# Two of three out sums of the second group go to the score banks

**Profiler page.** How to read it: one execution, slowest core, us unless ns; L and a number is a source line. 1 busy time by engine, 2 the same in 40 slices (tenths; PEclk the granted TensorE clock), 3 DMA queues, 4 the chain that set the end, 5 groups by cost and what they waited for, 6 DMA issues and landing times.

```text
span 114.9 us, 3527 instructions
## 1 busy us (share of the span) xinstructions
PE 105.4 (92%) x1381; PEld 94.7 (82%) x1381; DVE 76.8 (67%) x240; ACT 72.3 (63%) x200; POOL 21.3 (19%) x34
## 2 busy tenths in 40 slices
PE   6999899999999999999999999999769899978950
PEld 4688899997799989799988989999768798876920
DVE  0566909276935787159486978986947779988661
ACT  4577584587898776937855378662366466749260
POOL 7004514554057400000592000000000000000000
PEclk9999999999999999999999999999999859999999
DMA  2999999100000000000000000000000000000202
GB/s 73 338 358 409 406 418 409 59 0 6 3 0 6 3 0 6 0 6 0 0 0 6 0 0 6 6 0 0 3 0 6 3 0 6 0 0 0 73 9 77
DMA packets 4123, 7.73 MB, mean 67 GB/s; under 512 B 1292, under 2 KB 2444, under 8 KB 3980
## 3 DMA queue, kind: packets, MB, share of 16 engines
q1 hardware_dynamic: 3740, 7.24, 17.3%
q10 hardware_dynamic: 368, 0.28, 0.8%
HBM read 7.08 MB, written 0.44 MB: 65 GB/s over the span
## 4 chain that ended last, share of the span: by engine, by line
PE 71%; DVE 11%; DMA 5%; issue 4%; ACT 3%; SPq 3%; DVEq 0%
PE proj L928 12%; PE score L1007 8%; PE outp L1052 7%; DMA x_f<-x_t 5%; PE proj L913 5%; PE outp L892 5%; PE trans L1031 4%; PE proj L920 3%; PE proj L917 3%; PE proj L914 3%; PE proj L921 3%; DVE wqk_f L754 2%; PE proj L1077 2%; PE proj L1082 2%; PE proj L1070 2%
## 5 line engine op out<-in xcount | busy, mean ns | idle before, releaser
L540 ACT ACTIVATE pt_t<-trans,image_t 108x216 f32<-108x216 f32 (+1 forms) x42 | 14.6, 425 | 3.7 <-PE trans L1031 3.3
L1007 PE MATMUL score<-k_t,q_t 64*36 64x37 f32 (+1 forms) x416 | 10.5, 196 | 0.0
L1007 PEld LDWEIGHTS score<-k_t,q_t 64*36 64x36 f32 x416 | 9.0, 111 | 1.6 <-issue 1.0
L700 DVE TENSOR_REDUCE mx_t<-score 128x8 f32<-128x296 f32 (+2 forms) x16 | 7.1, 445 | 4.6 <-PE score L1015 4.1
L524 ACT ACTIVATE score<-d_t 128x296 f32<-128x296 f32 (+2 forms) x16 | 6.6, 413 | 5.3 <-DVE d_t L703 5.3
L713 DVE TENSOR_REDUCE sm_t<-score 128x8 f32<-128x288 f32 (+1 forms) x16 | 7.0, 438 | 4.3 <-ACT score L524 4.2
L1077 PE MATMUL proj<-wo_hi,x_hi 128*108 128x192 f32 (+1 forms) x36 | 9.6, 267 | 0.0
L1082 PE MATMUL proj<-wo_hi,x_lo 128*108 128x192 f32 (+1 forms) x36 | 9.3, 258 | 0.0
L1079 PE MATMUL proj<-wo_lo,x_hi 128*108 128x192 f32 (+1 forms) x36 | 9.2, 256 | 0.0
L500 ACT ACTIVATE q_t<-proj 128x288 f32<-128x288 f32 x12 | 5.0, 417 | 6.5 <-PE proj L921 6.3
L561 ACT ACTIVATE ln_ln<-ln_mv,const 108x1 f32<-108x1 f32 (+1 forms) x12 | 3.6, 297 | 8.6 <-DVE ln_mv L742 8.6
(11 more groups left out here) (193 smaller groups left out, 334.2 us busy)
## 6 DMA issues: line engine op xcount, KB each, us to landing
ffn_f<-f_w SPq DMA_DIRECT2D x1, 1088.0 KB, 12.1
wqk_f<-w_qk SPq DMA_DIRECT2D x2, 512.0 KB, 8.0
x_f<-x_t SPq DMA_DIRECT2D x2, 432.0 KB, 6.3
wv_f<-w_v SPq DMA_DIRECT2D x1, 768.0 KB, 7.2
wo_f<-w_out SPq DMA_DIRECT2D x1, 768.0 KB, 9.7
x_f<-x_t SPq DMA_DIRECT2D x2, 288.0 KB, 4.9
tw_f<-tok_w SPq DMA_DIRECT2D x2, 256.0 KB, 4.7
wqk_f<-w_qk SPq DMA_DIRECT2D x2, 256.0 KB, 5.5
```

Of the source, the lines that this page charges most:

```text
L540: nc.scalar.activation(pt_t[:, n % 2, 0:tiles, :, i], trans[0:ROWS, 0:tiles, :, 0:TOK], ACT.Copy, scale=image_t[:, i:i + 1]).then_inc(spli ...
L1007: ins = nc.tensor.matmul(s[64 * h:64 * h + TOK, im, 0:width], q, k_t[rows, n % QK_RING, im, 0:width], start=(kind == "attn" and im == 0), ...
```

**Starting point.**

| | before |
|---|---|
| time, median of 3 runs | 116.01 us (115.96 to 116.57) |
| the profiled execution's own time | 116.7 us |
| its span in the profile | 114.9 us |
| TensorE matmuls busy | 105.4 us (92%), 1381 matmuls |
| VectorE busy | 76.8 us (67%) |
| ScalarE busy | 72.3 us (63%) |
| GpSimd busy | 21.3 us (19%) |
| mean granted TensorE clock | 0.985 |

**Reference program.**

```python
h = _L0_tok_ref(x, Wp, bp)                               # (16, 36, 768) -> (16, 36, 192)
h = _layernorm(h + _L0_attn_ref(h, w_qkv, w_out, b_out))
h = _layernorm(h + _L0_ffn_ref(h, Wqk, bqk, Wv, bv, conv_w, conv_b, glob, pos_bias, Wg1, bg1, Wg2, bg2, Wp, bp))

# inside _L0_attn_ref
out = jnp.einsum('blhw,blwhd->blhd', weights, v_win)
out = out.reshape(b, l, HEADS * HEAD_DIM)
return jnp.einsum('blf,fe->ble', out, w_out) + b_out     # the out sums; h and the normalisation follow
```

**Patch.** For the second group (`g == 1`), the out sums of token tiles 0 and 1 are put into `score[0]` and `score[1]`. They take no bank of the ring. Ahead of each, TensorE waits until the attention entry that used the score bank (10 or 11) is normalised; ahead of the scores of entries 12 and 13 it waits until the tile's normalisation has read the sum. The third tile's sum takes a ring bank as before.

```diff
+        def in_score(key):
+            return key[0] == GROUPS - 1 and key[1] < 2
+
...
-            elif kind == "outa":
+            elif kind == "outa" and not in_score(key):
                 plan("out", key, (tok_s, norms.index(("", *key)) + 1))
...
         def bank(kind, key):
+            if kind == "out" and in_score(key):
+                return score[key[1]]
             return proj[uses[(kind, key)] % 3]
...
                 if n >= 2:
                     pe.wait_ge(normed, n - 1)
+                if kind == "ffn" and g == 0:
+                    pe.wait_ge(tok_s, norms.index(("", GROUPS - 1, n % 2)) + 1)
...
             def project_out(g, t):
                 pe.wait_ge(wo_lo_s, 1)
-                b = take("out", (g, t))
+                if in_score((g, t)):
+                    pe.wait_ge(normed, ENTRY_OF[("attn", g, PAIRS - 2 + t)] + 1)
+                    b = bank("out", (g, t))
+                else:
+                    b = take("out", (g, t))
                 residual(b, g, t, 0)
                 for p in range(PAIRS - 1):
                     add_pair(b, g, t, p)
```

**Forecast.** TensorE was taken to set the pace where the change acts; 116.0 us less about 0.6 us arriving at the turn gave 115.4 us, between 114.3 and 116.0, with 0.55 for faster by over 0.5%.

**Effect.** The edit saved 0.59% of the run time.

The kernel after takes 115.49 us (median of 20 runs, 114.98 to 115.96); the kernel before took 116.09 us in the same comparison (20 runs, 115.78 to 116.77). The ratio is 0.9941, with a 95% interval of 0.9928 to 0.9954: a gain of 0.68 us (0.53 to 0.84), as 116.09 x (1 - ratio) gives it.

A forecast was written before the change was run, and what follows sets the result against it.

The forecast's parts named there:

- The wait goes and nothing new is waited for: Ahead of projection 12, TensorE's 0.61 us idle for the second tile's normalisation goes; the added waits are already met.
- The projection of entry 12 about 0.77 us earlier: On TensorE, projection 12 starts at about 82.46 us in place of 83.23, its q sum ending about 0.77 us sooner.
- 0.59 us of it reach the q copy: ScalarE is in the third tile's deviation until 84.01 us, so the q copy moves only from 84.62 to about 84.03.
- What the turn waits for: The convolution's copy frees the bank the turn takes second; the turn moves from 85.69 to about 85.1 us.
- A vanished clock drop would bring about 1 us more: TensorE at half clock, 91.0 to 94.4 us: full rate needs about 1.7 of 3.4 us, winning about 1 us more (114.4).
- less idle time might make the drop vanish: The half clock from 91.0 to 94.4 us follows a thin stretch; less idle time before it may remove the drop.
- the longer or second drop: Slower side: the shifted thin stretch draws a longer or second clock drop, costing up to 1.7 us (117.1).

The follow-up runs named there:

- the experiments' comparison: The unchanged kernel before, measured again in a comparison of its own as the base for the follow-up ratios: 116.06 us (23 runs).

**Why the prediction was right, and what it mis-sized.**

**The main cause.** Before the change, the projection of the first expert entry (entry 12) took the projection-ring bank that still held the second group's second out sum, and TensorE idled until VectorE had normalised it. With the two sums in the score banks this wait is gone, and the kernel is 0.68 us faster (0.53 to 0.84; medians 116.09 and 115.49 us). With all sums in their new banks and only that wait put back, the kernel took 116.29 us, and TensorE's idle time of 0.61 us ahead of the projection was back. With the second tile's sum alone in a score bank it took 115.19 us, with the first tile's alone 116.23 us. So the second tile's move carries the gain, and the first tile's adds about 0.06 us to it (from the first statistics to the turn to features, `tr`, the transposes of the three normalised tiles: 4.62 us without it and 4.56 us with it, each in one profiled execution).

**The wait goes and nothing new is waited for: right.** The prediction said that TensorE's wait for the second tile's normalisation disappears and that the waits the change adds are met already. The profile before shows 0.61 us of idle time at this place, and the kernel after none. Wherever the projection waits, it starts 0.25 to 0.26 us after the end of the normalisation that holds its bank: the second tile's in the kernel before (82.97 and 83.23 us), with the wait put back and with the first tile's sum alone moved, the first tile's with the second tile's sum alone moved (81.71 and 81.97 us). The new waits, for attention entries 10 and 11 ahead of the sums and for the normalisations ahead of the scores of entries 12 and 13, are met by then: TensorE shows no new idle time at any of them.

**The projection of entry 12 about 0.77 us earlier: right.** It started 0.87 us after the start of the last out sum's last matmul before, and 0.09 us after it now: 0.78 us.

**0.59 us of it reach the q copy: the mechanism right, the size too small.** The q copy is ScalarE's copy of the q sum of entry 12 out of PSUM. ScalarE is held by the third tile's deviation (`ln_rs`), and not all of the gain arrives, as forecast. But the prediction let the copy begin 0.02 us after the end of that row. The copy begins 0.09 us before that end (83.76 against 83.65 + 0.20), so 0.70 us arrive instead of 0.59, and 0.71 us at the turn to features instead of 0.6. Such an overlap stood in the profile before: the second copy of entry 12 began at 85.02 us, 0.10 us before the end of the q copy (84.62 + 0.50). Behind the turn the kernel moves as one block: the last normalisation starts 25.12 us after it in the kernel after and in the kernel with the wait put back alike. The trace's 0.71 us and the measured 0.68 us agree, and so the forecast of 115.4 us came close to the measured 115.49 us.

**What the turn waits for.** The profile names the third tile's normalisation on VectorE as the releaser of the turn in every kernel. The prediction took ScalarE's second copy of entry 12 (the convolution's, `qc_t`) to be what ends last, as it frees the ring bank that the turn takes second. The rows bear that out: the turn starts 0.09 to 0.11 us after the end of that copy in all six profiled executions, while its distance from the end of the named row is 0.92 us before, 0.21 after, 0.27 with the second tile's sum alone, and 0.93 with the wait put back. The Trainium skill, Perfetto Trace Analysis, section DVE / Act Engine Instruction, says that the end shown for such an instruction is where its write is acknowledged and the semaphore is pushed, with the propagation behind it; the nearly constant 0.09 to 0.11 us agree with that. The turn is now held from two sides, since the third tile's normalisation ends only 0.12 us ahead of the copy (84.61 and 84.73).

**A vanished clock drop would bring about 1 us more: this step failed.** The prediction priced the stretch at half clock (91.0 to 94.4 us, 3.4 us of matmuls that would take 1.7 us at full rate) at about 1 us of the end. It cost 0.24 us in the profiled execution of the kernel before: from the turn to the last normalisation that one took 25.36 us, and the five profiled executions without the drop 25.12 to 25.14 us. While TensorE runs that stretch, VectorE works through a chain of small operations on the expert gate's weights, with the softmax of entry 13 and the convolution behind it. The chain's one listed wait there is 0.29 us for ScalarE, in both kernels, and none is for TensorE. The chain was as fast with the half clock as without: 8.18 us from the maxima of entry 12 to the convolution in both (96.14 less 87.96; 95.27 less 87.09). The prediction saw that VectorE and ScalarE are busy there, but did not follow the chain.

TensorE's rows show where its loss went. Before:

```profile
94.97 0.35 PE L928 MATMUL proj<-ffn_hi,h_lo 128*108 128x192 f32 x2
95.25 0.72 PE L1052 MATMUL outp<-pt_t,wv_f 108*64 108x108 f32 x12
...
96.80 0.33 PE L928 MATMUL proj<-ffn_hi,h_hi 128*72 128x192 f32 x1
```

and after:

```profile
92.60 0.35 PE L933 MATMUL proj<-ffn_hi,h_lo 128*108 128x192 f32 x2
93.53 0.72 PE L1059 MATMUL outp<-pt_t,wv_f 108*64 108x108 f32 x12 [0.58 <-ACT pt_t L545]
...
95.65 0.33 PE L933 MATMUL proj<-ffn_hi,h_hi 128*72 128x192 f32 x1
```

Beyond the 0.87 us by which everything was later there, TensorE had fallen 1.50 us behind at the first of these rows, 0.85 us at the second and 0.28 us at the third. At full clock it stood idle for 0.58 us at the second and for another 0.27 us ahead of the third; at half clock it used that slack to catch up. The Trainium skill, TensorE: Matmul & The Clock Gate, section Terms, takes the penalty as the throttled time times the share of the clock that is missing. That is 1.7 us here, an estimate by that page, near the 1.50 us that TensorE itself was behind; the end lost 0.24 us.

The prediction also held that less idle time might make the drop vanish. The rows do not bear that out. The kernels with the wait put back and with the first tile's sum alone moved have the idle times of the kernel before (0.61 and 0.91 us), and their profiled executions kept the full clock from 91.0 to 94.4 us.

The times of single executions do not show 1 us either. Their mean clock lies below 0.98 in some and above 0.99 in others; the few between are left out:

| kernel | below 0.98: runs, mean time | above 0.99: runs, mean time |
|---|---|---|
| before (the experiments' comparison) | 8 of 23, 116.18 us | 13 of 23, 116.02 us |
| after | 6 of 20, 115.65 us | 11 of 20, 115.40 us |
| wait put back | 3 of 12, 116.45 us | 8 of 12, 116.32 us |
| first tile only | 6 of 12, 116.51 us | 6 of 12, 116.06 us |

The group with the lower clock is 0.13 to 0.45 us slower. That is not much more than the scatter inside a group (115.36 to 115.96 us for the six runs of the kernel after), so the price of the lower clock is known only roughly, but in no kernel is it near 1 us. With the second tile's sum alone moved, the one run of six with the lower clock took 115.08 us and was even faster than the mean of the five others, 115.32 us. The lower clock comes in 8 of 23 runs before and 6 of 20 after: these counts show no effect of the change on it. A mean clock of 0.971 to 0.976 amounts to 5.5 to 6.6 us at half clock, an estimate from (1 - mean clock) x 114 us / 0.5, where the profiled execution of the kernel before, at 0.985, had 3.4 us. So the longer or second drop that the prediction priced at up to 1.7 us on the slower side did come in single runs, before and after the change alike, and cost no more than the table shows. In which stretch those executions ran at the lower clock is not known, as none of them was profiled.

**What stays open.** The kernel with the wait put back is 0.24 us slower than the kernel before by ratio, at an interval that touches 1 (1.0000 to 1.0043), while its trace shows nothing slower in the stretch of the change (5.27 us to the turn in both). Whether that is more than scatter was not tried; the six profiled executions differ by up to 0.70 us before the change acts. What decides whether the clock drops is open as well: with matmuls of zeros in two of TensorE's idle stretches none of six runs had a mean clock below 0.98, but with the second tile's sum alone moved and no such matmuls it was only one of six.

**What to carry to other kernels.**

When a ring of buffers makes an engine wait, write down who takes which bank, three takings back, and find the one holder that is released last: moving that one out can bring the whole gain, and moving its neighbour none. Then follow the gain to the next engine that must act on it and see when that engine is free, since this bounds what arrives. Before a price is put on a slower clock, look for the chain on the other engines in the same stretch: here TensorE fell 1.50 us behind beside a chain of VectorE that did not wait for it, and the end lost 0.24 us.

**What was not expected of the hardware.**

ScalarE's rows overlap. The q copy's row begins 0.09 us before the end of the small activation ahead of it (83.76 against 83.85), and the kernel before shows 0.10 us between its two copies of entry 12 (85.02 against 85.12). So the end of a row of ScalarE is not the time at which its next row can start, and beside rows of 0.2 to 0.5 us this 0.1 us matters.

The mean clock of one and the same kernel (the kernel after) differed between executions from 0.971 to 1.000, and the runs with the lower clock were 0.13 to 0.45 us slower in four kernels, up to two thirds of what the change gains. A profiled pair, one with the drop and one without, overstates the change here: 1.1 us of span for 0.68 us of time, with 0.24 us put down to the clock and 0.16 us to different starts ahead of the change.
